# Row maxima of four heads at once from rounded queries half a tile ahead, and the preparation around it moved

**Trace summary.** How to read it: one execution, slowest core, us unless ns; L and a number is a source line. 1 busy time by engine, 2 the same in 40 slices (tenths; PEclk the granted TensorE clock), 3 DMA queues, 4 the chain that set the end, 5 groups by cost and what they waited for, 6 DMA issues and landing times.

```text
span 528.1 us, 6386 instructions
## 1 busy us (share of the span) xinstructions
PE 428.2 (81%) x2096; PEld 271.7 (51%) x2096; DVE 339.8 (64%) x931; ACT 283.8 (54%) x529; POOL 130.6 (25%) x155
## 2 busy tenths in 40 slices
PE   1716788899779999998779989996699999889656
PEld 1414353347346655655356746574366656546424
DVE  5895256447994575649966695579955766743423
ACT  3214253445647467637547487457474776476143
POOL 5356000101712120402622202215312204201210
PEclk9855597699988989999989999999989999979958
DMA  6004105010310205020501123202302050100101
GB/s 247 1 17 103 42 1 114 10 53 2 81 42 1 83 2 121 25 71 2 119 2 49 35 50 72 94 1 46 77 1 82 2 122 4 41 2 2 42 0 40
DMA packets 16608, 25.11 MB, mean 48 GB/s; under 512 B 2240, under 2 KB 8768, under 8 KB 16576
## 3 DMA queue, kind: packets, MB, share of 16 engines
q1 hardware_dynamic: 14720, 19.20, 14.9%
q0 software_dynamic: 1040, 3.67, 2.0%
q10 hardware_dynamic: 816, 1.84, 0.9%
HBM read 7.40 MB, written 4.19 MB: 22 GB/s over the span
## 4 chain that ended last, share of the span: by engine, by line
PE 54%; DVE 25%; ACT 13%; DMA 4%; issue 2%; SPq 1%; POOL 0%; POOLq 0%; DVEq 0%; ACTq 0%
PE ps_w L284 8%; PE ps_b L355 7%; PE ps_o L392 5%; PE ps_o L389 5%; ACT e L630 4%; PE ps_a L376 4%; PE ps_w L427 4%; DVE nmax L900 4%; PE ps_w L293 3%; PE ps_w L339 3%; PE ps_w L295 3%; PE ps_w L294 3%; PE ps_a L380 3%; PE ps_w L277 2%; DVE xr L941 2%
## 5 line engine op out<-in xcount | busy, mean ns | idle before, releaser
L900 DVE TENSOR_REDUCE nmax<-ps_b 128x2 f32<-128x308 f32 x256 | 110.1, 472 | 62.4 <-PE ps_b L355 59.1
L355 PE MATMUL ps_b<-kb,xq 98*128 98x308 f32 x256 | 84.9, 395 | 15.4 <-DVE nmax L900 12.9
L630 ACT ACTIVATE e<-ps_a 128x512 f32<-128x512 f32 x160 | 85.0, 612 | 20.1 <-PE ps_a L380 11.4
L355 PEld LDWEIGHTS ps_b<-kb,xq 98*128 98x128 f32 x256 | 48.5, 202 | 55.1 <-DVE nmax L900 37.0
L376 PE MATMUL ps_a<-xq,kb 102*128 102x512 f32 x128 | 48.1, 458 | 15.1 <-ACT e L630 9.5
L634 ACT ACTIVATE osb<-ps_o 128x512 f32<-128x512 f32 x32 | 19.1, 597 | 57.2 <-PE ps_o L392 57.2
L1100 POOL TENSOR_TENSOR nm<-mv,minus_one 128x4 f32<-128x4 f32 x17 | 3.3, 196 | 168.9 <-DVE mv L815 168.9
L1133 POOL TENSOR_TENSOR qh<-xd,ot 128x1024 fp32r<-128x1024 f32 x7 | 16.5, 2353 | 100.4 <-ACT ot L678 100.4
L916 DVE RECIPROCAL rl<-ps_o 128x16 f32<-128x16 f32 x32 | 8.2, 256 | 50.3 <-PE ps_o L400 50.2
L389 PE MATMUL ps_o<-e,vr 128*128 128x512 f32 x64 | 39.1, 696 | 0.7 <-ACT e L630 0.7
L376 PEld LDWEIGHTS ps_a<-xq,kb 102*128 102x128 f32 x128 | 23.0, 194 | 30.1 <-ACT e L630 19.2
(11 more groups left out here) (142 smaller groups left out, 900.3 us busy)
## 6 DMA issues: line engine op xcount, KB each, us to landing
xq<-qh SPq DMA_DIRECT2D x64, 128.0 KB, 2.4
x_in<-x SPq DMA_DIRECT2D x9, 512.0 KB, 3.5
xq<-ql SPq DMA_DIRECT2D x32, 128.0 KB, 2.4
out<-rt POOLq DMA_DIRECT2D x7, 512.0 KB, 3.4
w<-weights ACTq DMA_DIRECT2D x1, 1024.0 KB, 9.7
xq<-ct SPq DMA_DIRECT2D x64, 8.0 KB
cx<-context SPq DMA_DIRECT2D x4, 154.0 KB, 3.6
w<-weights ACTq DMA_DIRECT2D x1, 512.0 KB, 5.2
```

Of the source, the lines that this page charges most:

```text
L355: pe.matmul(ps_b[:, u % 2, 0:2 * M].rearrange("p (a m) -> p a m", a=2), xq[0:ROW_MAX, par, g, P * j:P * j + P], kb[0:ROW_MAX, kp, g, :, 0: ...
L630: nc.scalar.activation(e[:, n % 10, :], ps_a[:, n % 3, :], ACT.Exp).then_inc(e_ready, 1)
L900: dve.tensor_reduce(nmax[:, u // 2, 2 * (u % 2):2 * (u % 2) + 2], ps_b[:, u % 2, 0:2 * M].rearrange("p (a m) -> p a m", a=2), AX_X, ALU.ma ...
```

**Timings so far.**

- Time, median of 3 (lowest to highest): 531.37 us (527.37 to 531.97)
- Profiled execution: its own time, span: 529.9 us, 528.1 us
- Busy: PE, DVE, ACT, POOL: 428.2, 339.8, 283.8, 130.6 us
- Chain that ended last: PE, DVE, ACT, DMA: 54%, 25%, 13%, 4%
- 283 to 340 us: PE busy, DVE busy, granted clock: 53.05, 38.89 us of 57, 1.00
- 0 to 58 us: PE busy, DVE busy, granted clock: 24.25, 41.07 us of 58, 0.71
- 500 to 528 us: PE busy, DVE busy, granted clock: 15.11, 9.48 us of 28, 0.73

**Reference program.**

```python
# x (4, 1024, 256), ctx (4, 154, 256), 16 heads of 16, SCALE = 8/16
xn = layernorm(x)                              # over 256, no gain
q, k, v = heads(xn @ Wq.T), heads(ctx @ Wk.T), heads(ctx @ Wv.T)
q = layernorm(q, ln_g, ln_b) * SCALE           # over the 16 of a head
k = layernorm(k, ln_g, ln_b)
x = x + merge(softmax(q @ k.T) @ v) @ Wp.T + bp
y = layernorm(x)
prev = shift(y, 1)                             # the row before, 0 at first
xr, xk = mu_r*y + (1-mu_r)*prev, mu_k*y + (1-mu_k)*prev
return x + sigmoid(xr @ W_r.T) * (square(relu(xk @ W_k.T)) @ W_v.T)
```

**Modification.**

- Maxima: 64 partitions of the rounded (fp32r) queries are multiplied by keys masked per head, so one product holds four heads and 128 keys in 512 columns; the 26 other keys of four row tiles come in a fifth pair of products with 416 columns. Of each tile 20 reductions replace 32, and they run half a tile ahead of the exponentials. The maxima are joined by one operation, no longer split, and transposed and placed twice a tile in place of four times.
- Head gain, bias and SCALE enter in the ACT copies that follow the transposes of queries and keys, where they are per-partition constants.
- The norm of x over its row is no longer applied to x: Wq's column mean is taken off its rows and the variance enters as a floor in the head norm.
- The keys and values of all batches are projected in the prologue; stacking goes by masks on POOL and by DMA, no longer by DVE copies and PE transposes inside the odd rounds.
- Moved to POOL: normalising queries, the low part of queries, differences of neighbouring rows, the second square and low part of the feed-forward, the gate, and the last output. The rounding of the queries moves from ACT to DVE.
- The feed-forward's value product and the gating of tile t-2 are now in round t; the tail has those of the last two tiles. ps_a has two buffers (three before), ps_w three (two before).

```diff
-                pe.matmul(ps_b[:, u % 2, 0:2 * M].rearrange("p (a m) -> p a m", a=2),
-                          xq[0:ROW_MAX, par, g, P * j:P * j + P], kb[0:ROW_MAX, kp, g, :, 0:M],
-                          start=True, stop=True).then_inc(b_ready, 1)
+            def score_pair(t, kc, pair):
...
+                if pair < J:
+                    for q in range(2):
+                        rows_ = slice(QUAD * q, QUAD * q + QUAD)
+                        pe.matmul(ps_b[:, q, :].rearrange("p (i m) -> p i m", i=4),
+                                  qh[rows_, kc, P * pair:P * pair + P], kmh[rows_, buf, kc, :, 0:M0],
+                                  start=True, stop=True).then_inc(b_ready, 1)
+                else:
+                    for j in range(J):
+                        for q in range(2):
...
+                            last = pe.matmul(ps_b[:, q, 4 * M1 * j:4 * M1 * (j + 1)].rearrange("p (i m) -> p i m", i=4),
+                                             qh[rows_, kc, P * j:P * j + P], kmh[rows_, buf, kc, :, M0:M],
+                                             start=True, stop=True)
...
+            def join_maxima(t, kc):
...
+                dve.tensor_tensor(cs[:, :, :, :], *by_head, ALU.min).then_inc(cs_ready, 1)
...
+            def q_scale(t, hf, bank):
...
+                nc.scalar.activation(qf[:, hf, :], ps_w[:, bank, :], ACT.Identity, scale=gb_q[:, 0:1],
+                                     bias=gb_q[:, 1:2]).then_inc(qf_ready, 1)
...
+                dve.tensor_scalar(floor[:, :], mv[:, 0, :, 1], EPS, EPS * EPS, ALU.mult, ALU.add).then_inc(floor_ready, 1)
...
+            def q_low(t):
...
+                    pool.tensor_tensor(ql[:, hf, :], qf[:, hf, :], qh[:, hf, :].bitcast(F32),
+                                       ALU.subtract).then_inc(ql_ready, 1)
...
+            def differences(t):
...
+                pool.tensor_tensor(xd[:, :, :], x2t[:, t % 2, :, 1:T + 1], x2t[:, t % 2, :, 0:T],
+                                   ALU.subtract).then_inc(xd_ready, 1)
+            def kact_low(t):
...
+                steps.then(pool.tensor_tensor(ka[:, :, :], ka[:, :, :], ka[:, :, :], ALU.mult))
+                pool.tensor_tensor(kal[:, :, :], ka[:, :, :], kah[:, :, :].bitcast(F32), ALU.subtract).then_inc(kact_split, 1)
...
+            for b, bank in ((1, 0), (2, 1), (3, 2)):
+                keys(b, bank)
+            for pair in range(PAIRS):
+                score_pair(0, 0, pair)
+            maxima_transposed(0, 0)
+            score_pair(0, 1, 0)
```

More of the change, by code:

```diff
@@ L162, in xattn_ffn @@
[L162 to L169, removed]
@@ L185, in xattn_ffn @@
[L185 to L191, removed]
-        block = stack.enter_context(nc.Block())
[L199 to L206, removed]
+        wq_begun, mean_ready, wq_ready, wk_ready, columns_ready, w_high, w_split = sems(
+            "wq_begun mean_ready wq_ready wk_ready columns_ready w_high w_split")
@@ L209, in _, with spread, half_of @@
+        def spread(ap, n):
+            return ap.unsqueeze(2).broadcast_to([P, n, D])
+        def half_of(ap, hf):
+            return ap[:, 2 * hf:2 * hf + 2, :].rearrange("p j c -> p (j c)")
         @block.sync
         def _(sp):
[L211 to L218, removed]
@@ L229, in place_maxima @@
[L229 to L246, removed]
@@ new lines, in stack_keys @@
+            def stack_keys(b):
+                wait(sp, a_ready, EXPS * 2 * (b - 1))
+                sp.wait_ge(masked, b + 1)
+                for row in (ROW_HI, ROW_LO):
+                    for r in range(4):
+                        own = slice(2 * (r % 2), 2 * (r % 2) + 2)
+                        sp.dma_start(kb[row:row + 32, b % 2, r:G:4, :, 0:M].bitcast(F32),
+                                     kmh[32 * r:32 * r + 32, b % 2, :, own, :].bitcast(F32)).then_inc(keys_stacked, 16)
+                sp.wait_ge(low_masked, b + 1)
+                for r in range(4):
+                    sp.dma_start(kb[ROW_HI2:ROW_HI2 + 32, b % 2, r:G:4, :, 0:M].bitcast(F32),
+                                 kml[32 * r:32 * r + 32, :, :, :].bitcast(F32)).then_inc(keys_stacked, 16)
@@ new lines, in place_maxima, with one_round @@
+            def place_maxima(t, kc):
+                wait(sp, a_ready, EXPS * (t - 1))
+                sp.wait_ge(ct_copied, 2 * t + kc + 1)
+                for j in range(2):
+                    sp.dma_start(xq[ROW_MAX + j:ROW_MAX + j + 1, t % 2, 4 * kc:4 * kc + 4, :].bitcast(F32),
+                                 ct[4 * j:4 * j + 4, :].bitcast(F32)).then_inc(max_placed[j], 16)
+            def one_round(t):
+                place_maxima(t, 1)
+                if t % 2 == 1 and t + 1 < BLOCKS:
+                    stack_keys((t + 1) // 2)
+                if t + 1 < BLOCKS:
+                    stack_queries(t + 1)
+                if t + 2 < BLOCKS:
+                    load_x(t + 2)
+                if t + 1 < BLOCKS:
+                    place_maxima(t + 1, 0)
@@ L261, in _ @@
+            sp.dma_start(aux_sb[:, :], aux).then_inc(aux_in, 16)
+            load_x(0)
+            for b in range(B):
+                sp.dma_start(cx[:, b], context[b]).then_inc(cx_in, 16)
+            load_x(1)
+            stack_keys(0)
+            stack_queries(0)
+            place_maxima(0, 0)
+            for t in range(BLOCKS):
+                one_round(t)
             sp.wait_ge(stored, 16 * BLOCKS)
@@ L296, in project_parts @@
                 last.then_inc(done, 1)
[L298 to L303, removed]
-            def queries(t, hf):
-                pe.wait_ge(x1t_copied, 2 * (t + 1))
-                free(hf)
-                project_rows(x1t, WQ, hf, q_ready)
-                reader[hf] = [(q_squared, 2 * t + hf + 1)]
@@ new lines, in q_transposed, with keys @@
+            def q_transposed(t, hf, bank):
+                pe.wait_ge(qn_ready, 2 * (t + 1))
+                free(bank)
+                transpose_tiles(qn, hf, bank, qt_ready)
+                reader[bank] = [(qf_ready, 2 * t + hf + 1)]
+            def keys(b, bank):
+                pe.wait_ge(cx_in, 16 * B)
+                pe.wait_ge(rest_gathered, 1)
+                free(bank)
+                for kc in range(KC):
+                    tokens = cx_rest[:, kc].rearrange("p b m -> p (b m)") if b == REST else cx[:, b, kc, 0:M0]
+                    last = pe.matmul(ps_w[:, bank, :], tokens, w[:, kc, KEPT[WK]:KEPT[WV] + 1, :].rearrange("p a b -> p (a b)"),
+                                     start=(kc == 0), stop=(kc == KC - 1))
+                last.then_inc(kp_ready, 1)
+                reader[bank] = [(kv_copied, PROJECTED[b])]
@@ L368, in attend @@
                 for n in range(first, last + 1):
                     gr, k = n // 5, n % 5
-                    if k in (0, 2):
-                        pe.wait_ge(max_placed[k // 2], 16 * (GROUPS * t + gr + 1))
-                    wait(pe, e_ready, EXPS * t + ((-1, 0, -2)[n] if n < 3 else n - 2))
+                    if n == 0:
+                        pe.wait_ge(stacked, 16 * 12 * (t + 1))
+                        pe.wait_ge(keys_stacked, 16 * 12 * (t // 2 + 1))
+                    if k == 0 and gr % 2 == 0:
+                        for j in range(2):
+                            pe.wait_ge(max_placed[j], 16 * (2 * t + gr // 2 + 1))
@@ L526, in _ @@
-            pe.wait_ge(centred, 1)
-            keys(0)
-            pe.wait_ge(centred, 2)
             for hf in range(2):
-                queries(0, hf)
-            q_transposed(0)
-            keys_transposed(0, 0, 4)
-            score_units(0, 0, 0, UNITS - 1)
-            maxima_transposed(0)
+                x1_transposed(0, hf, hf)
+            pe.wait_ge(const_ready, 1)
+            pe.wait_ge(wq_begun, 1)
+            for kc in range(KC):
+                ins = pe.matmul(ps_w[:, 2, 0:C], averages[:, :], w[:, kc, KEPT[WQ], :], start=(kc == 0), stop=(kc == KC - 1))
@@ new lines, in _ @@
+            ins.then_inc(mean_ready, 1)
+            reader[2] = [(wq_ready, 1)]
+            pe.wait_ge(wk_ready, 1)
+            keys(0, 0)
+            keys(REST, 1)
+            pe.wait_ge(wq_ready, 1)
+            queries(0, 0, 2)
+            queries(0, 1, 0)
+            keys_transposed(0, 1)
+            for hf in range(2):
+                q_transposed(0, hf, 2 - 2 * hf)
+            for hf in range(2):
+                x1_transposed(1, hf, 1 + hf)
+            for b, bank in ((1, 0), (2, 1), (3, 2)):
+                keys(b, bank)
@@ L535, in _ @@
+            for pair in range(PAIRS):
+                score_pair(0, 0, pair)
+            maxima_transposed(0, 0)
+            score_pair(0, 1, 0)
             pe.wait_ge(w_split, 2)
-            rounds(one_round)
+            for t in range(BLOCKS):
+                one_round(t)
             last = BLOCKS - 1
-            o_transposed(last)
+            weigh_values(last, 3)
+            ffn_values(last - 1, 0, 1)
+            values_transposed(last, 3)
+            ffn_values(last - 1, 1, 2)
@@ new lines, in norm2, with x2_copy @@
```

(239 more changed lines are left out.)

1208 lines of the change are left out of this document (535 added, 673 removed).

**Forecast.** The prediction took TensorE to set the pace in a round. It summed prologue 60, round 0 41, six rounds of 48, round 7 41 and tail 44 to 474 us, range 445 to 502.

**Effect.** Run time went up by 1.4%.

The changed kernel takes 534.25 us (median of 10 runs, 531.91 to 535.14) against 531.04 us before (median of 10, 526.17 to 532.10): 1.0137 times as long, 95% interval 1.0109 to 1.0165. The ratio compares the fast executions of each kernel; the kernel before also has a slower state, to which its profiled execution (529.9 us) belongs, so that the two medians alone give a ratio of only 1.006. The change made the kernel a little slower; 474 us was forecast.

A forecast was written before the change was run, and what follows sets the result against it.

The forecast's parts named there:

- one wait of 2 us a round: Between second norm and feed-forward, POOL's differences then DVE's mix would make TensorE wait some 2 us a round.
- a round of 48 us: Each of the six full rounds, 1 to 6, would take about 48 us after the change.
- 3 to 4 us for the maxima: In every round, halved transposes of maxima and their DMA off the chain would save 3 to 4 us of TensorE and waits.
- Round 7 and the tail together: Round 7 would take 41 us; the tail, with a second value product and POOL's squares, gate and output, about 44 us.
- round 0: The first round, without exposed maxima, would fall from about 52 to about 41 us.
- the prologue: With the other batches' projections and many small DMAs it would grow from about 57 to about 60 us.
- What the keys cost: Keys leaving the three odd rounds, about 62.5 us each against 50.0, would save 3 x 12.5 = 37 us.
- The maxima saved little: On DVE, 32 reductions of 472 ns become 20 wider ones; the maxima themselves would save little.
- The strongest way to slower: POOL's in-order list stalls queries and feed-forward: six full rounds of 58 us, about 535 us in all; slower given 0.07.

The follow-up runs named there:

- r5_tail_dve: The changed kernel with the last tile's differences, second square, low part, gate and output sum on DVE, not POOL: 530.54 us, ratio 1.0109 to the kernel before.

**Why the prediction of 474 us was wrong.**

**Main cause of the outcome.** The change took work off TensorE, DVE and ACT, but in rounds 1 to 7 it left too little TensorE work (4.2 us in round 3) between the output projection of the tile before and the first products that are held up by its second norm; the two were 14 us apart before. TensorE now waits twice in a round. In round 3 it waits 4.6 us for ACT, which is held by the second norm, and 2.5 us for the mix of neighbouring rows on DVE, which follows POOL's differences; behind these waits it works for 4.9 and 3.7 us at a granted clock of 0.54 and 0.57. With the second norm and the feed-forward put later in the same program, the time fell to 502.73 us, 0.9546 times the kernel before. With 2.1 us added to the norm's chain alone, rounds 1 to 6 grew by 2.5 us each on average, while those of the kernel before did not grow at all.

**The step that failed: one wait of 2 us a round.** The forecast made a round of 48 us from the 50 us of a round without keys, less 3 to 4 us for the maxima, plus a wait of some 2 us behind POOL's differences and the mix. That wait came, 2.4 to 3.8 us in rounds 1 to 6, near the forecast. What stood at nothing in the sum is the wait for the second norm itself just ahead of it, 4.5 to 4.6 us in each of these rounds, and the lowered clock behind both. In round 3 TensorE is busy 46.8 of 55.2 us, so it waits 8.4 us in all. Of the busy time some 4.84 x 0.46 + 3.64 x 0.43 = 3.8 us are due to the lowered clock (an estimate from the busy times and granted clocks of the two stretches). Without both, the round's work is 43.0 us. The same comes out with useless products put into the waits: TensorE is busy 49.3 us, 6.4 of them added, at a clock of 1.00. So TensorE's work was not the miss; the waits were, and what they cost in clock: 56.0 us a round against 48. Six rounds of this are 48 us of the miss of 57 us by span. Round 7 and the tail together, 96.8 us against 85, are 12 more, round 0 is 2, and the prologue gave back 4.5.

**What was not seen.** The sum counted durations of POOL and not the list orders. In the longer wait POOL has only 1.7 us of small operations (237.9 to 239.7 us). TensorE waits there for ACT: the copy of the attention's output that it needs next stands behind the second norm in ACT's order, and the norm is not ready. With the copy ahead of the norm TensorE would still have stood before the transposes of the normalised rows, until the norm ended at 241.8 us, 1.0 us before the copy did. DVE's list matters as well: two reductions of maxima, 1.3 us, stand between the residual and the statistics of the norm, and two more end at 248.5 us, 0.1 us after POOL's differences, just ahead of the mix. So in round 3 a quicker POOL alone would not have started the mix sooner. The order of all four engines was in the whole diff; it would have shown only four exponentials products, two pairs of score products, one weighing and one transposing of values between the last output projection and the normalised rows' transposes.

**What the keys cost.** The forecast put them at 12.5 us in an odd round, as against an even round of 50.0 us. The even rounds before took 50.0, 48.3 and 48.3 us and the odd ones 64.6, 64.1 and 64.2, so it was nearer 15. The 14.2 us of waits and 14.0 us of transposes that the forecast gave to the odd rounds are sums over the whole execution, the prologue's keys included. This favoured the forecast and does not explain the miss.

**The clock.** The sum left it out, though the kernel before showed 0.71 and 0.73 in its thinly filled prologue and tail, against 1.00 from 283 to 340 us. The windows of the kernel before, in the form of those of round 3 above:

```profile
0.00:58.00 58.00, 24.25 (x75) 15.68 (x75) 41.07 (x116) 15.94 (x29) 28.84 (x46) 0.71 0.29 84
...
283.00:340.00 57.00, 53.05 (x298) 35.32 (x291) 38.89 (x104) 37.24 (x69) 14.55 (x16) 1.00 0.25 69
...
500.00:528.00 28.00, 15.11 (x56) 10.02 (x56) 9.48 (x21) 10.28 (x16) 1.57 (x4) 0.73 0.06 19
```

In round 3 of the changed kernel the granted clock was 0.54 behind the 4.6 us wait, and, with needless products put into the two waits, it was 1.00 over the whole round (the run's window 206.39 to 258.73 us, TensorE busy 49.32 of 52.34 us):

```profile
206.39:258.73 52.34, 49.32 (x297) 33.45 (x297) 30.75 (x76) 25.77 (x47) 20.26 (x18) 1.00 0.28 70
```

That kernel took 510.06 us, where the changed kernel took 534.25; 6.4 us of added work shortened a round by 2.9 us.

**What held.** The keys did leave the odd rounds: 64.6, 64.1 and 64.2 us became 56.1, 55.2 and 55.2, and 50.9, 49.2 and 49.2 with the second norm and the feed-forward put later. Round 0 (42.7 us, 41 forecast) came out as reckoned; the prologue, forecast to grow to 60 us, shrank from 57.9 to 55.5. The maxima saved little, as forecast: their reductions take 99.6 us of DVE (82.2 in the wide ones) in place of 110.1.

**Why slower and not level.** By stage of the two profiled executions the change gives 2.4 us in the prologue, 8.3 in round 0 and 3.5 in rounds 1 to 6, and takes 9.8 in round 7 and 7.3 in the tail, 2.9 us net by span. The ratio of 1.0137 is some 7 us; the rest of it has not been placed in a stage. Round 7 has the same two waits (4.9 and 3.2 us) and no next tile. In the tail 3.1 us are POOL's: with the last tile's elementwise work on DVE the tail took 43.5 us in place of 46.6, though the whole time of that run is not clearly apart from the changed kernel's. Of the rest, 1 us is the last norm, done by ACT alone (2.08 us in place of 1.10), and little of it can be the value product of the tile before, for the last residual comes only 0.6 us later after the last weighing than it did. The remainder was not isolated.

**The strongest way to slower** that the prediction named was POOL's in-order list, with 58 us a round and 535 us in all. It came near the measured 56.0 and 534.25 us largely by luck: TensorE waits on the second norm's whole chain, of which POOL's part in the longer wait is 1.7 us.

**What to carry to other kernels.**

When a change reorders the lists of several engines, count for each dependence that leaves TensorE and returns how much TensorE work stands between the two ends, and set it against the sum of the steps on the way; busy times alone don't show it. Where the work falls short, move the consumer later before making anything faster. Count a wait of several us at more than its length: here the products behind waits of 4.6 and 2.5 us ran at a granted clock of 0.54 and 0.57. To learn whether an engine's chain is on the path, lengthen it by a known amount in both kernels: the one whose stages grow by that amount has no slack there.

**What the runs showed of the hardware that was not expected.**

Needless TensorE work paid for itself: 56 transposes of 128x128 in each of seven rounds, put where it waits, took the span from 531.0 to 509.5 us. POOL took 1.90 us and 2.35 us for a difference and a low part of 1024 elements a partition, DVE 1.23 and 1.22 us (the tails of the changed kernel and of r5_tail_dve), so POOL took 1.5 and 1.9 times as long. DVE's mix took 1.52 us in round 3 and 2.17 us in round 2, where POOL was masking keys at the same time (L1091, 3.57 us from 191.66 us); that POOL's work is the reason was not tried alone.
